# Expert stage: the product with the down matrix from two fp32r parts in place of one fp32 product

### What is the reference?

```python
def _expert(x, Wg, Wu, Wd):
    return jax.nn.silu(x @ Wg.T) * (x @ Wu.T) @ Wd.T
...
scores, idx = jax.lax.top_k(probs, TOP_K)                       # TOP_K = 2 of 8
cw = (jax.nn.one_hot(idx, E_ROUTED, dtype=x.dtype) * scores[..., None]).sum(-2)
for e in range(E_ROUTED):
    out = out + cw[..., e:e + 1] * _expert(x, Wg[e], Wu[e], Wd[e])   # Wg, Wu: 512 x 256; Wd: 256 x 512
```

### Which lines change?

The turned activations are cut into two fp32r parts, by ScalarE (a copy) and VectorE (a subtraction). For each tile ScalarE and VectorE read the tile's expert number and make two fp32r parts of that expert's down matrix, in two buffers by turns. The product becomes three fp32r products for each of four chunks, twelve matmuls of 256 columns in place of four fp32 ones. TensorE no longer reads the expert number for the down product. The two parts of the matrix and the buffer `y` lie in a place of their own.

```diff
         def turn_acts(t, par):
             pe.wait_ge(ev["acts_done"], t + 1)
-            pe.wait_ge(ev["aT_copied"], t)
+            pe.wait_ge(ev["aT_cut"], t)
...
-        def down(i, r, e):
-            pe.wait_ge(ev["aT_copied"], R * i + r + 1)
+        def down(i, r):
+
+            t, par = R * i + r, r % 2
+            pe.wait_ge(ev["aT_copied"], t + 1)
+            pe.wait_ge(ev["wd_cut"], t + 1)
             pe.wait_ge(ev["y_done"], R * i + max(r - 1, 0))
-            for m in range(FC):
-                mm = pe.matmul(ps_y[:, r % 2, 0:D], acts_T[:, m, :], mem["wd_e"][:, bass.ds(e, 1), m, :],
-                               start=(m == 0), stop=(m == FC - 1))
+            for n, (a, b) in enumerate(((0, 0), (0, 1), (1, 0))):
+                if a == 1:
+                    pe.wait_ge(ev["aT_cut"], t + 1)
+                for m in range(FC):
+                    mm = pe.matmul(ps_y[:, r % 2, 0:D], short(acts_T[:, a, m, :]), short(wd[:, par, b, m, :]),
+                                   start=(n == 0 and m == 0), stop=(n == 2 and m == FC - 1))
             mm.then_inc(ev["down_made"], 1)
...
+        def shorten_down(i, r):
+
+            e = expert(act, R * i + r)
+            if isinstance(i, int) and i == 0 and r == 0:
+                act.wait_ge(mem["down_done"], 2 * B)
+            elif isinstance(i, int) and i == 0 and r == 1:
+                act.wait_ge(mem["acc_stored"], 16 * B)
+            else:
+                act.wait_ge(ev["down_made"], R * i + r - 1)
+            act.activation(short(wd[:, r % 2, 0, :, :]), mem["wd_e"][:, bass.ds(e, 1), :, :].rearrange("p e m n -> p (e m) n"),
+                           ACT.Copy).then_inc(ev["wd_shortened"], 1)
+
         def body(i, last):
...
-                act.activation(acts_T[:, :, :], ps_a[:, :].rearrange("p (m n) -> p m n", m=FC),
+                act.activation(short(acts_T[:, 0, :, :]), ps_a[:, :].rearrange("p (m n) -> p m n", m=FC),
                                ACT.Copy).then_inc(ev["aT_copied"], 1)
-
+                if more:
+                    shorten_down(i + (r + 1) // R, (r + 1) % R)
...
+        def cut_acts(t):
+            dve.wait_ge(ev["aT_copied"], t + 1)
+            dve.wait_ge(ev["down_made"], t)
+            dve.tensor_tensor(short(acts_T[:, 1, :, :]), ps_a[:, :].rearrange("p (m n) -> p m n", m=FC), acts_T[:, 0, :, :],
+                              ALU.subtract).then_inc(ev["aT_cut"], 1)
+
+        def cut_down(i, r):
+            e = expert(dve, R * i + r)
+            dve.wait_ge(ev["wd_shortened"], R * i + r + 1)
+            if not (isinstance(i, int) and i == 0 and r < 2):
+                dve.wait_ge(ev["down_made"], R * i + r - 1)
+            dve.tensor_tensor(short(wd[:, r % 2, 1, :, :]), mem["wd_e"][:, bass.ds(e, 1), :, :].rearrange("p e m n -> p (e m) n"),
+                              wd[:, r % 2, 0, :, :], ALU.subtract).then_inc(ev["wd_cut"], 1)
...
                 if not (last and r >= R - 2):
                     copy_x(t + 2, par)
+                cut_acts(t)
                 if not (last and r == R - 1):
                     act(t + 1, 1 - par)
+                    cut_down(i + (r + 1) // R, (r + 1) % R)
                 weigh(i, r)
```

More of the change, by code:

```diff
@@ L937, in stage_mix @@
             for name, shape in (("T", [P, 2, DC, P]), ("rest", [P, 2, DC, P]), ("gate", [P, 2, F]), ("acts", [P, 2, F]),
-                                ("acts_T", [P, FC, P]), ("y", [P, 2, D])):
+                                ("acts_T", [P, 2, FC, P])):
                 mem["x_" + name] = alias.enter_context(nc.sbuf_tensor("x_" + name, shape, FP32))
@@ L979, in stage_mix @@
         mem["acc_done"] = ev["acc_done"]
+        mem["down_done"] = ev["down_made"]
         mem["unit_used"] = [sem(f"unit_used{n}") for n in range(NG)]
@@ L1655, in expert_programs @@
     wg_rest, wu_rest, w_short, slot, x_in = (mem[n] for n in ("wg_rest", "wu_rest", "w_short", "slot", "x_in"))
-    x_T, x_rest, gate, acts, acts_T, y = (mem["x_" + n] for n in ("T", "rest", "gate", "acts", "acts_T", "y"))
+    x_T, x_rest, gate, acts, acts_T, y, wd = (mem["x_" + n] for n in ("T", "rest", "gate", "acts", "acts_T", "y", "wd"))
     ps_x, ps_a, ps_y = turn[:, 0, :], turn[:, 1, :], made
@@ L1659, in expert_programs @@
     y_added = sem("y_added")
-    names = ("x_turned xT_copied x_cut gate_made up_made silu acts_done acts_turned aT_copied down_made y_done "
-             "dma_begun")
+    names = ("x_turned xT_copied x_cut gate_made up_made silu acts_done acts_turned aT_copied aT_cut down_made y_done "
+             "wd_shortened wd_cut dma_begun")
     ev = {n: sem("x_" + n) for n in names.split()}
@@ L1667, in ps_up, with expert @@
         return pairs[:, 1 - par, which, :]
+    def expert(eng, t):
+        return eng.value_load(tile_i[0:1, 1, bass.ds(t, 1)], min_val=0, max_val=E - 1)
     def sync(sp):
@@ L1732, in turn_acts @@
             mm.then_inc(ev["acts_turned"], 1)
-        def down(i, r, e):
-            pe.wait_ge(ev["aT_copied"], R * i + r + 1)
+        def down(i, r):
+            t, par = R * i + r, r % 2
+            pe.wait_ge(ev["aT_copied"], t + 1)
+            pe.wait_ge(ev["wd_cut"], t + 1)
             pe.wait_ge(ev["y_done"], R * i + max(r - 1, 0))
-            for m in range(FC):
-                mm = pe.matmul(ps_y[:, r % 2, 0:D], acts_T[:, m, :], mem["wd_e"][:, bass.ds(e, 1), m, :],
-                               start=(m == 0), stop=(m == FC - 1))
+            for n, (a, b) in enumerate(((0, 0), (0, 1), (1, 0))):
[4 more added lines that the diff above has]
+                                   start=(n == 0 and m == 0), stop=(n == 2 and m == FC - 1))
             mm.then_inc(ev["down_made"], 1)
-        def expert(t):
-            return pe.value_load(tile_i[0:1, 1, bass.ds(t, 1)], min_val=0, max_val=E - 1)
         for e in range(2):
@@ L1748, in tensor @@
         pe.wait_ge(mem["tiles_listed"], 1)
-        first = expert(0)
+        first = expert(pe, 0)
         for t in range(2):
@@ L1761, in body @@
                 if more:
-                    following = expert(t + 1)
+                    following = expert(pe, t + 1)
                     up(t + 1, 1 - par, 0, following)
@@ L1768, in body @@
                     up(t + 1, 1 - par, 1, following)
-                down(i, r, expert(t))
+                down(i, r)
         with pe.Fori(0, LOOPS - 1) as i:
@@ L1784, in body @@
                 t, par = R * i + r, r % 2
-                if not (last and r == R - 1):
+                more = not (last and r == R - 1)
+                if more:
                     silu(t + 1, 1 - par)
@@ L1788, in body @@
                 act.wait_ge(ev["down_made"], t)
-                act.activation(acts_T[:, :, :], ps_a[:, :].rearrange("p (m n) -> p m n", m=FC),
+                act.activation(short(acts_T[:, 0, :, :]), ps_a[:, :].rearrange("p (m n) -> p m n", m=FC),
                                ACT.Copy).then_inc(ev["aT_copied"], 1)
+                if more:
+                    shorten_down(i + (r + 1) // R, (r + 1) % R)
+        act.wait_ge(mem["tiles_listed"], 1)
+        shorten_down(0, 0)
         silu(0, 0)
-        with act.Fori(0, LOOPS - 1) as i:
+        body(0, False)
+        with act.Fori(1, LOOPS - 1) as i:
             body(i, False)
@@ L1812, in act @@
             dve.tensor_tensor(acts[:, par, :], gate[:, par, :], ps_up(par, 1), ALU.mult).then_inc(ev["acts_done"], 1)
+        def cut_acts(t):
[10 more added lines that the diff above has]
+                              wd[:, r % 2, 0, :, :], ALU.subtract).then_inc(ev["wd_cut"], 1)
         def weigh(i, r):
             dve.wait_ge(ev["down_made"], R * i + r + 1)
-            if not (isinstance(i, int) and i == 0 and r < 2):
+            if isinstance(i, int) and i == 0 and r < 2:
+                dve.wait_ge(mem["acc_stored"], 16 * B)
+            else:
                 dve.wait_ge(y_added, 16 * (R * i + r - 1))
@@ L1832, in vector @@
         copy_x(1, 1)
+        cut_down(0, 0)
         act(0, 0)
@@ L1938, in program @@
             mem["w_short"] = later.enter_context(nc.sbuf_tensor("w_short", [P, E, 2, DC, F], FP32))
+            for name, shape in (("x_wd", [P, 2, 2, FC, D]), ("x_y", [P, 2, D])):
+                mem[name] = later.enter_context(nc.sbuf_tensor(name, shape, FP32))
         until_cut = ctx.enter_context(ExitStack())
```

### Where does the old version spend its time?

The page is one execution under the profiler, slowest core; times in us unless marked ns, Lnnn a source line. Parts: engine busy times, 40 slices in busy tenths (PEclk is TensorE's granted clock), DMA queues, the critical chain, the costliest instruction groups (busy, mean ns, idle before and its releaser), DMA issues.

```text
span 1194.7 us, 20457 instructions
## 1 busy us (share of the span) xinstructions
PE 1153.7 (97%) x5606; PEld 692.7 (58%) x5607; DVE 783.8 (66%) x1404; ACT 504.7 (42%) x890; POOL 394.6 (33%) x515
## 2 busy tenths in 40 slices
PE   7998999999999999999999999979999999999996
PEld 3654333333333333466655677647888888888885
DVE  3688888888888887678888777873333333333332
ACT  4444777777777777532223221521222122212221
POOL 3002621011110101223334443362544454445443
PEclk9998999999999999999999999988999999999999
DMA  9885332332223322043214443102333333333332
GB/s 309 262 265 172 86 91 82 94 92 82 87 83 86 106 68 86 1 159 103 45 66 106 106 107 74 50 16 48 49 49 53 53 46 51 53 53 49 49 53 36
DMA packets 108686, 105.33 MB, mean 88 GB/s; under 512 B 42464, under 2 KB 97904, under 8 KB 108624
## 3 DMA queue, kind: packets, MB, share of 16 engines
q1 hardware_dynamic: 90528, 81.18, 23.8%
q0 software_dynamic: 18112, 23.57, 11.5%
HBM read 64.88 MB, written 39.68 MB: 88 GB/s over the span
## 4 chain that ended last, share of the span: by engine, by line
PE 80%; DVE 7%; issue 2%; ACT 1%; DMA 1%; POOL 0%; POOLq 0%; DVEq 0%; ACTq 0%
PE mix_pairs L73 17%; PE pv L673 10%; PE mix_made L1738 10%; PE by_key L662 10%; PE by_query L653 8%; PE mix_pairs L1250 6%; PE mix_pairs L1259 4%; PE mix_turn L1731 3%; PE mix_made L1235 2%; PE mix_made L1206 2%; PE mix_turn L1711 1%; PE by_query L694 1%; PE mix_turn L1190 1%; PE mix_made L1223 1%; DVE wu_rest L899 1%
## 5 line engine op out<-in xcount | busy, mean ns | idle before, releaser
L746 DVE TENSOR_REDUCE k_neg_max<-by_query 128x2 f32<-128x1024 f32 x240 | 282.7, 1219 | 55.5 <-PE by_query L653 54.8
L806 ACT ACTIVATE k_wu_e<-by_key 128x512 f32<-128x512 f32 x512 | 278.4, 601 | 84.8 <-PE by_key L662 81.3
L662 PE MATMUL by_key<-k_wg_e 99*128 99x512 bf16 x512 | 180.6, 386 | 3.1 <-DVE pv L782 3.0
L1690 POOL DMA_INDIRECT out_rows<-x_y,k_slot x72 | 113.9, 1582 | 181.9 <-DVE x_y L1819 159.5
L1780 ACT ACTIVATE x_gate<-mix_pairs 128x512 f32<-128x512 f32 x72 | 43.0, 597 | 304.9 <-PE mix_pairs L73 304.9
L653 PE MATMUL by_query<-k_wg_e 96*128 96x512 bf16 x480 | 145.0, 383 | 0.3
L1738 PE MATMUL mix_made<-k_wd_e,x_acts_T 128*128 x576 | 136.0, 379 | 0.8 <-ACT x_acts_T L1789 0.8
L673 PE MATMUL pv<-k_wu_e,k_wd_e 128*17 128x512 f32 x1024 | 134.6, 598 | 0.3 <-ACT k_wu_e L806 0.3
L73 PE MATMUL mix_pairs<-w_short,x_T 128*128 x288 | 134.2, 466 | 0.0
L662 PEld LDWEIGHTS by_key<-k_wg_e 99*128 99x128 bf16 x512 | 42.4, 97 | 144.2 <-ACT k_wu_e L806 80.8
L1738 PEld LDWEIGHTS mix_made<-k_wd_e,x_acts_T 128*128 128x128 f32 x576 | 108.8, 189 | 18.8 <-issue 1.0
(11 more groups left out here) (220 smaller groups left out, 1718.8 us busy)
## 6 DMA issues: line engine op xcount, KB each, us to landing
k_wg_e<-kept_qk SPq DMA_DIRECT2D x384, 64.0 KB, 2.1
kept_qk<-k_qk_parts SPq DMA_DIRECT2D x32, 384.0 KB, 3.1
kept_v<-k_v_ones SPq DMA_DIRECT2D x8, 544.0 KB, 5.6
k_wd_e<-kept_v SPq DMA_DIRECT2D x32, 136.0 KB, 2.7
k_wu_e<-in_xT POOLq DMA_DIRECT2D x8, 512.0 KB, 6.5
kept_heads<-k_wd_e SPq DMA_DIRECT2D x8, 512.0 KB, 3.0
k_heads_in<-kept_heads SPq DMA_DIRECT2D x8, 512.0 KB, 11.2
k_wg_e<-in_wg_e SPq DMA_DIRECT2D x8, 512.0 KB, 7.8
```

Of the source, the lines that this page charges most:

```text
L662: pe.matmul(by_key[:, key_bank(job), :], k_rows[0:SROWS, g, h, kt * P:(kt + 1) * P], q_rows[0:SROWS, g, h, :], start=True, stop=True).then ...
L746: dve.tensor_reduce(neg_max[:, g % 2, 2 * n:2 * n + 2], by_query[:, bank:bank + 2, :], AX.X, ALU.max, negate=True).then_inc(query_read, 1)
L806: act.activation(probs[:, key_tile(j) // 2 * G + j // 2 % G, j % 2, :], by_key[:, key_bank(job), :], ACT.Exp, scale=float(HD) ** -0.5).the ...
L1690: pool.indirect_dma_start(out=dram["out"], in_=y[:, r % 2, :], in_offset=None, compute_op=ALU.add, out_offset=bass.IndirectOffsetOnAxis(ap ...
```

### How long did it take before?

| what | value |
|---|---|
| median of 3 executions | 1198.03 us |
| profiled execution, own time | 1196.53 us |
| its span, first to last instruction | 1194.7 us |
| mean granted TensorE clock | 0.989 of full speed |
| TensorE matmul busy | 1153.7 us, 97% of the span |
| VectorE busy | 783.8 us, 66% |
| ScalarE busy | 504.7 us, 42% |
| GpSimd busy | 394.6 us, 33% |
| 850 to 1150 us: TensorE busy | 299.86 us, clock 1.00 |
| 850 to 1150 us: VectorE busy | 116.43 us |
| 850 to 1150 us: ScalarE busy | 63.03 us |
| 850 to 1150 us: GpSimd busy | 147.94 us |

### What was predicted before the run?

TensorE was taken to bound the expert stage at 5.17 us a tile; the down product going from 1.73 to 1.56 us saves 0.17 us a tile, 12 us over 72 tiles, giving 1186 us, range 1174 to 1197.

### What happened to the run time?

The edit hardly moved the run time (-0.22%).

| | median us | lowest to highest | runs |
|---|---|---|---|
| before | 1197.49 | 1196.25 to 1199.83 | 9 |
| after | 1195.12 | 1192.54 to 1196.41 | 9 |

The ratio of after to before is 0.9978, with a 95% interval of 0.9967 to 0.9988: faster by 0.22%, about 2.4 us. The forecast was 1186 us, in a range of 1174 to 1197.

The account below looks back on a forecast made before the run.

Parts of the forecast that it names:

- TensorE bounds the expert stage: Expert stage: TensorE busy throughout the steady stretch while other engines wait, 58 tiles in 300 us, 5.17 us a tile.
- The old down product at 1.73 us: Expert stage on TensorE: the fp32 down product that goes, 1.96 us less one gate matmul of 0.23 us.
- The new one at 1.56 us: New down product on TensorE: twelve fp32r matmuls of 256 columns at 0.13 us, the middle of three sizes.
- the prediction's first case: New down product: the extra 0.02 us is per column, so a 256-column matmul takes 0.118 us and twelve 1.41 us.
- the prediction had 12: Down products over 72 tiles: 0.17 us saved a tile with the middle size, 12 us in all.
- two loads 0.11 us apart: TensorE weight loads: two start 0.11 us apart, so a load should hide behind a 256-column matmul.
- the way to 1238 us: Down product: loads of 0.19 us don't hide, twelve matmuls take 2.3 us, 0.55 more a tile; slower had chance 0.12.
- What is added elsewhere does not bind: VectorE, ScalarE and the output's adds: the added cuts and later weighing were claimed not to limit the kernel.
- budgets: Work a tile: VectorE 2.0 us plus 0.69 and 1.22, 3.9 of 5.0 us; ScalarE 1.1 us plus 1.05.
- said to be ready when the last four matmuls ask for it: Down product: the rest of the activations is ready at about the last four matmuls' start or before.
- the weighing comes some 0.3 us later: VectorE's weighing of a tile: some 0.3 us later, which the output's adds can bear.

### Why was the prediction wrong?

The main cause: the cheaper down product saves 23.1 us in the sum of its own times, and two new waits on TensorE, both made by the work that the change puts on VectorE, gave 21.4 us of it back. One, 12.7 us, stands ahead of the gate products: TensorE reads the next tile's expert number behind a wait for the late rest of the activations. The other, 8.7 us, comes from the gathers of rows, issued 0.67 us later a tile (4.13 us behind the down product's end in place of 3.46), as the add ahead of them waits for a later weighing. With VectorE's and GpSimd's order changed, and nothing taken out, the kernel took 1176.73 us, 21 us less than the kernel before, where the change as it stands took 1195.12 us, 2.4 us less.

- That TensorE bounds the expert stage, at 5.17 us for each of 72 tiles: right for the kernel before. With the change it was no longer quite so. From the end of one down product to the end of the next, TensorE took 5.16 us on average before, 5.11 after, and 4.86 with the waits gone.
- The old down product at 1.73 us: right, 1.73 us in the chain of waits. The Trainium skill, in "FP8 and Floating Point Precision", section "TensorE Precision Notes", says that a true fp32 product takes four passes through the array. The trace fits this: it shows four products of 256 columns as eight records of 0.216 us, which as sixteen passes would be 0.108 us each, near the 0.117 us of one fp32r product of as many columns.
- The new one at 1.56 us, from 0.13 us a matmul: too dear. Twelve took 1.40 us, 0.117 us each, which was the prediction's first case, an overhead per column. The saving is 0.33 us a tile and 23.1 us in all, where the prediction had 12. That the measured time still lies between 1174 and 1197 us, and 0.22% under the kernel before, is luck: 11 us too little on this side and 21 us left out on the other offset each other in part. The weight loads hide behind 256 columns, as it argued from two loads 0.11 us apart; the way to 1238 us, by loads that don't hide, did not come about.
- "What is added elsewhere does not bind" is the step that failed. The prediction took it from budgets, and put the waits at nothing. The budgets were about right (VectorE worked 216 us of 300, where 3.9 us of 5.0 a tile would be 234), but a budget does not say when a result comes. What cost the 21.4 us was the place of two pieces of work in VectorE's order; the next two points tell of them.
- The rest of the activations (what their fp32r part leaves), said to be ready when the last four matmuls ask for it: it did come before the array needed it, 0.28 us into the product (median), where the ninth matmul, the first to use it, starts after 0.9 us (8 x 0.117). But the wait for it stands in TensorE's instruction stream, and what stands behind it, reading the next tile's expert number (0.30 us for the load alone) and the branch at the loop's end, did not begin until it was met: in all 72 tiles the first of it started 0.06 us after the subtraction's end. In one tile the next weight load came 1.11 us after that end, where 1.02 us of loads at their pace were left. The gate product behind came some 0.1 us late in most tiles and about 0.5 us at each loop's edge (the loop takes eight tiles a pass): 12.7 us in all. Moving that read ahead of the product took the gap away inside the loop (110.6 to 102.5 us of gate products); making the activations' rest earlier, with TensorE's program untouched, took it away everywhere (98.1 us, against 111.8 with the same weighing order and the late cut). There waits for gathers ahead of the down product helped; with these gone as well, 0.15 to 0.20 us stayed at the loop's edge. The Trainium skill, in "Perfetto Trace Analysis", section "Per-instruction lifecycle: what the profiler-reported window actually captures", says that on every engine the wait for a semaphore falls outside the window that the profiler reports. The trace agrees: no row of TensorE shows this wait, only the start of the register operation behind it, 0.06 us after the subtraction.
- That the weighing comes some 0.3 us later, which the output's adds can bear: it started 0.77 us after the down product's end (median), against 0.13 before, as it stood behind the 1.22 us cut of the matrix. The adds could bear it, but the gather of the tile four on, issued by GpSimd behind each add, could not. It cost 7.2 us in the turns of the gathered rows (TensorE's transposes, which wait for the gather) and 1.5 us at the end of the kernel. With the gather put ahead of the add and nothing else changed, no turn waited any more and the kernel took 1187.51 us; with the weighing put ahead of the cut instead, 1191.64 us, as GpSimd's adds then took 2.05 us in place of 1.58 and the gathers were issued only 0.06 us earlier.
- Removing the sequencer's gap inside the loop alone, by reading the expert number ahead of the down product, left it no faster than the kernel before (1197.03 us): the turns' waits grew by 7.1 us while the gate products lost 8.1. Two limits lay within about 0.1 us a tile of each other, so taking the first away was worth little without the second.

What stays open: why the kernel with the expert number read earlier is not just equal to the kernel after but 2 us above it. Its runs scatter from 1192.9 to 1198.8 us. In its one profile the expert stage is 0.8 us shorter but begins 1.4 us later, by a step of 1.5 us between 539 and 559 us, in the mixing stage, which the edit does not touch. The kernel with this edit and an earlier weighing, and the one with weighing, cut and gather earlier, show the same step. Whether it belongs to a kernel or to a single execution, one profile of each can't say.

### What carries over to other kernels?

Where a change shortens the work of the busiest engine, list what that engine's instruction stream has to do between two products (waits, register loads, a branch) and from which wait on. Here that took 1.11 us, and 1.02 us of the product were left. So a wait for a late operand belongs behind that work, or its operand must come early. Put new work on a helper engine behind whatever the other engines wait for, and follow each result round its whole loop (here: weighing, add, gather, turn, product), not only to its next reader. When a gain does not show, sum each phase over the stage before and after; TensorE's busy share stayed at 96 to 97% here while 21 us were lost, most of it in gaps of 0.1 to 0.5 us.

### What did the runs show of the hardware?

- GpSimd's indirect add took 1.58 us where VectorE's 128x1024 subtraction from SBUF to SBUF did not fall on it, and 2.05 us on average with the weighing moved ahead, which made the two start within 0.6 us of each other (1005.47 and 1006.04 us). In that kernel the add's time grows with the overlap: 1.58 us with 0.07 us of it, 1.88 with 0.42, 2.21 with 0.75. The mechanism was not tried.

The two timelines of that kernel (VectorE, then GpSimd):

```profile
1005.47 1.23 DVE L1850 TENSOR_TENSOR x_wd<-k_wd_e,x_wd 128x1024 fp32r<-128x1024 f32 x1 [0.43 <-issue]
```

```profile
1006.04 2.12 POOL L1694 DMA_INDIRECT out_rows<-x_y,k_slot  x1 [1.56 <-DMA out_rows<-x_y,k_slot]
```

- An fp32r matmul cost the same per column at 256 columns (0.117 us) as at 512 (0.23 us), its 128x128 weight load included. Three of 256 columns took 0.35 us, one plain fp32 product of as many 0.43 us (1.73 us for four).
- A wait in the middle of TensorE's product held back the register work behind it: in all 72 tiles this started 0.06 us after the awaited subtraction had ended, while the matmul that needs its result started 0.65 us after that end (median).
